# Attention over 16 images: the loop over pairs of images written out image by image

**Profiler page.** The page is one execution under the profiler, slowest core; times in us unless marked ns, Lnnn a source line. Parts: engine busy times, 40 slices in busy tenths (PEclk is TensorE's granted clock), DMA queues, the critical chain, the costliest instruction groups (busy, mean ns, idle before and its releaser), DMA issues. The chain is left out here.

```text
span 2126.7 us, 39735 instructions
## 1 busy us (share of the span) xinstructions
PE 1889.8 (89%) x12215; PEld 1303.6 (61%) x12215; DVE 1308.4 (62%) x4064; ACT 985.2 (46%) x1714; POOL 824.2 (39%) x1169
## 2 busy tenths in 40 slices
PE   6999999868998889888989860999999999999996
PEld 3676666642443434333434430898898888988985
DVE  3556666538777777787777827455555555454543
ACT  1454455514555555555555530544544454454430
POOL 2455555552333333333333322144434443444432
PEclk9999999978999999988989985999999999999997
DMA  2366555773543344444444312133423333333266
GB/s 66 102 219 214 197 197 197 247 247 83 137 122 110 110 121 127 112 127 110 110 118 139 103 50 96 33 61 67 90 43 82 67 71 60 65 69 66 41 157 209
DMA packets 181668, 246.92 MB, mean 116 GB/s; under 512 B 29197, under 2 KB 144406, under 8 KB 175383
## 3 DMA queue, kind: packets, MB, share of 16 engines
q1 hardware_dynamic: 155604, 210.74, 32.0%
q0 software_dynamic: 24576, 33.57, 9.5%
q10 hardware_dynamic: 1348, 0.93, 0.1%
HBM read 127.20 MB, written 117.44 MB: 115 GB/s over the span
## 5 line engine op out<-in xcount | busy, mean ns | idle before, releaser
L1088 DVE CUSTOM_DVE_ANT_0 sums_seen<-s_ps,future 128x512 bf16<-128x512 f32 (+3 forms) x1024 | 454.0, 487 | 140.8 <-PE s_ps L918 121.5
L1066 ACT ACTIVATE prob<-s_ps 128x512 f32<-128x512 f32 x640 | 363.9, 599 | 332.8 <-PE s_ps L934 327.9
L1230 POOL TENSOR_SCALAR_AFFINE_SELECT prob<-prob 128x256 f32<-128x256 f32 (+1 forms) x640 | 231.6, 363 | 500.1 <-ACT prob L1066 490.1
L1466 PE MATMUL out_ps<-w_part,h_part 128*128 128x256 f32 x3072 | 365.7, 280 | 10.7 <-DVE out_part L1611 10.7
L1450 PE MATMUL h_ps<-exT_part,w_part 128*128 128x512 f32 x1536 | 362.6, 396 | 9.0 <-DVE exT_part L1566 6.9
L1410 POOL DMA_INDIRECT acc<-out,rows x128 | 205.9, 1608 | 417.5 <-DVE out L1614 314.5
L1466 PEld LDWEIGHTS out_ps<-w_part,h_part 128*128 128x128 f32 x3072 | 358.2, 189 | 12.1 <-DVE out_part L1611 12.1
L918 PE MATMUL s_ps<-k_stack,q_stack 96*128 96x512 bf16 (+3 forms) x1024 | 266.7, 324 | 91.3 <-DVE mx L1088 78.3
L1450 PEld LDWEIGHTS h_ps<-exT_part,w_part 128*128 128x128 f32 x1536 | 288.8, 190 | 71.8 <-DVE exT_part L1566 7.5
L1511 ACT ACTIVATE h_raw<-h_ps,b 128x512 f32<-128x512 f32 x256 | 176.3, 689 | 312.2 <-PE h_ps L1450 189.5
L1590 DVE TENSOR_TENSOR h_part<-h_raw,h_part 128x512 fp32r<-128x512 f32 x256 | 177.3, 693 | 198.1 <-ACT h_part L1511 198.1
(11 more groups left out here) (182 smaller groups left out, 2311.4 us busy)
## 6 DMA issues: line engine op xcount, KB each, us to landing
qk_dram<-qk_parts SPq DMA_DIRECT2D x64, 384.0 KB, 3.3
q_stack<-qk_dram SPq DMA_DIRECT2D x32, 768.0 KB, 6.3
k_stack<-qk_dram SPq DMA_DIRECT2D x32, 768.0 KB, 8.5
qk_dram<-qk_parts SPq DMA_DIRECT2D x64, 256.0 KB, 3.4
v_dram<-v_out SPq DMA_DIRECT2D x16, 1024.0 KB, 5.6
v<-v_dram SPq DMA_DIRECT2D x16, 1024.0 KB, 5.7
w_raw<-in_W SPq DMA_DIRECT2D x16, 1024.0 KB, 5.9
x_in<-in_x SPq DMA_DIRECT2D x16, 512.0 KB, 6.2
```

The costliest lines, as they stand in the source:

```text
L1066: nc.scalar.activation(prob[:, j % SLOTS, f, :], s2_ps[:, (j * FILLS + f) % 2, :], ACT.Exp, scale=DK ** -0.5).then_inc(s.e_done, 1)
L1088: last = nc.vector.tensor_tensor_reduce(spare[2 * x + n][:, 0:size], s1_ps[:, x, col:col + size], keep.future[:, N - size:N], 1.0, MASKED, ...
L1230: nc.gpsimd.affine_select(out=block, in_=block, compare_op=ALU.is_ge, fill=0.0, base=0, pattern=[[0, len(cols)], [1, P]][2 - len(block.sha ...
L1466: mm = pe.matmul(out_ps[:, i % 2, 0:C], h1[g % 2][a][:, f, i * P:(i + 1) * P], w2[c][:, f, :], start=(f == 0 and j == 0), stop=(f == FB - ...
```

**Old kernel.**

- median of three runs: 2127.64 us
- profiled execution: 2128.62 us
- its span: 2126.7 us
- TensorE busy: 1889.8 us (89%), 12215 matmuls
- VectorE busy: 1308.4 us (62%)
- ScalarE busy: 985.2 us (46%)
- GpSimd busy: 824.2 us (39%)
- row maxima (L1088, VectorE): 454.0 us, 1024 of 487 ns
- exponentials (L1066, ScalarE): 363.9 us, 640 of 599 ns
- instructions in all: 39735

**Task.**

```python
x = _L0_conv_ref(x, ...)              # non-local attention over each image, 16 images of 256 x 16 x 32
t = _to_tokens(x)                     # 16 images of 512 tokens x 256
t = t + _L1_attn_ref(_ln_t(t), ...)   # 16 heads of 16, causal, 512 tokens
t = t + _L1_ffn_ref(_ln_t(t), ...)    # 8 experts, each takes its top 128 tokens of each image
x = _from_tokens(t, x)

def _L1_attn_ref(x, w_qkv, b_qkv, w_out, b_out):
    ...
    scores = jnp.einsum('bhqd,bhkd->bhqk', q, k) * scale
    scores = jnp.where(causal, scores, -jnp.inf)
    attn_w = jax.nn.softmax(scores, axis=-1)
    attn = jnp.einsum('bhqk,bhkd->bhqd', attn_w, v)
    attn = attn.transpose(0, 2, 1, 3).reshape(B, T, C)
    return attn @ w_out + b_out
```

**Modification.**

`images` calls `step` for each of the 16 images with Python integers, so that every engine has the whole of attention as straight code without a loop, a branch or a register in its counts. The order of the work, the tiles and the waits stay as they are. `past(b, n)` was true for every image of the loop; it is now decided for each image, with the same result from image 2 on. The loops of projection and experts stay.

```diff
         def images(step, end):
 
             def all_of(eng):
-                for b in range(2):
+                for b in range(B):
                     for j in range(PAIRS):
-                        step(b, b, 1, j, True)
-                with eng.Fori(1, B // 2 - 1) as i:
-                    for slot in range(2):
-                        for j in range(PAIRS):
-                            step(2 * i + slot, slot, i + 1, j, True)
-                for b in range(B - 2, B):
-                    for j in range(PAIRS):
-                        step(b, b % 2, B // 2, j, b < B - 1)
+                        step(b, b % 2, b // 2 + 1, j, b < B - 1)
                 end()
             return all_of
```

**Effect.** The kernel now needs 1.2% less time.

The kernel after takes 2102.44 us (median of four runs, 2101.73 to 2102.95), the kernel before 2128.27 us beside it. The ratio is 0.9878, 95% interval 0.9865 to 0.9892: 26 us less. That is on the predicted side and inside the range (2101 to 2121), at its low end, and 8.6 us under the predicted 2111.

A forecast was written before the change was run, and what follows sets the result against it. VectorE and TensorE were taken to bound each other in attention, in a ring of two PSUM banks. The terms 13.9 + 3.5 - 2 + 1.5 gave about 17 us less, so 2111 us, range 2101 to 2121.

The forecast's parts named there:

- the five gaps lie on the path: Attention loop's back edges: VectorE's five gaps, 13.9 us in all, delay the end; TensorE stands still 2.62 us beside VectorE's 2.65.
- The price of one back edge: Attention loop on VectorE: 2.8 us gap plus 0.7 us slower clock, less 0.4 us waiting anyway, 3.1 us each.
- term for the slower clock: TensorE after each gap: matmuls take 0.63 instead of 0.38 us for some 3 us; 0.7 us per gap, 3.5 in all.
- The amount taken off: VectorE at the five back edges: without the gap it would still wait a little for TensorE; 2 us off in all.
- register arithmetic: Attention loop, ahead of the waits: it goes too, worth perhaps 1 or 2 us, since most hides in waits; 1.5 us summed.
- The check from the other side: Attention: image 1 to 2, mostly written out, 47.1 us against the loop's 49.06 each; 10 to 16 us gain after allowance.
- the strongest way to the other side: Attention's straight code must be fetched: one 2.8 us stop in each of twelve images adds 33 us, about 2145; slower: 0.04.

**Why the prediction was right, and by how much its terms were off.**

**The main cause.** About 20 of the 26 us come from five stops of VectorE that are gone, one at each back edge of its loop: 13.9 us in five gaps in the trace before, none in the one after. Each cost more than it lasted, because VectorE and TensorE bound each other in this stage and TensorE ran at half its clock for a while behind the gap. With the loop kept on VectorE alone, nearly all the loss was back (2123.7 us, ratio 0.9994), and with four idle operations put into the straight code at the same five places, a stop of 2.8 us each, 19.8 of the 26 us were back. The loop kept on TensorE alone gave 2099.7 us, on the other three engines 2101.2 us: no loss that can be measured. The rest of the gain lies in the images between the back edges and goes in part with VectorE's loop.

**That the five gaps lie on the path** was right. At the gap TensorE stood still for 2.6 us beside VectorE, and the images that contain one took 50.5 us on the mean, where they take 46.5 us as straight code.

**The price of one back edge was mis-sized, in its term for the slower clock.** The prediction put 2.8 us for the gap, 0.7 us for the slower clock behind it and took off 0.4 us, which VectorE would have waited for TensorE anyway: 3.1 us each, 15.4 in all. The runs give 4.0 us each, 20 in all: the five images with a back edge became 4.0 us shorter, and the five bare stops cost 19.8 us together. The amount taken off was about right: at the start of image 4, where the gap was, VectorE waits 0.34 us after the change. The slower clock was put at less than half of what it cost. It was to last some 3 us per gap with matmuls of 0.63 for 0.38 us, which by itself is 1.2 us and not 0.7. At image 4 it cost 1.5 us, and behind the five gaps together TensorE ran 24 us at 1.2 GHz. The mean granted clock in the five images was 0.90 before and is 0.94 after.

**The images between the back edges were mis-sized more.** The prediction gave register arithmetic 1.5 us in all and nothing else to these images. The six of them in the loop's stretch became 1.2 us shorter each, 7.4 us in all. The low clock explains little of that: the mean granted clock of five of the six is the same before and after, and of the sixth 0.93 and 0.96. With the loop kept on VectorE alone they were 0.7 us longer than in the straight code; where VectorE ran two passes of six images, the ten images with computed counts and no back edge were 0.34 us longer; with the bare stops they were 0.05 us longer. So a part goes with VectorE's loop and not with the stops. Register arithmetic is the candidate, and no run has it alone. The rest, 0.6 us an image, appears only where all the engines keep their loops and stays open; the intervals of the ratios are 3 us wide or more to either side, and the images' lengths come from one execution of each kernel.

**The check from the other side** pointed low, too. It took the stretch from image 1 to image 2, 47.1 us, for what an image without a loop takes. After the change the same stretch took 45.5 us. Its last two pairs of heads had been in the loop, but the runs don't put the difference down to that: the stretch took 45.5 us at a granted clock of 0.96 also where VectorE had its two long passes, and 46.9 us at 0.93 where TensorE alone kept its loop. In all eight kernels its length goes with its granted clock: 45.3 to 45.5 us at 0.96, 46.6 to 47.1 us at 0.93. One image is a poor reference when the clock moves it by more than a microsecond, which times eleven is as much as the 10 to 16 us that were to be found.

**That more code might cost something** was the strongest way to the other side. It was priced at one stop of 2.8 us in each of twelve images. It didn't happen: from 590 to 1160 us VectorE has 0.4 us of idle time without a releaser, in one place, though no instruction there is used twice.

**What to carry to other kernels.**

At the seams of a loop, look for the idle time "issue" on each engine by itself. If an engine stalls there and is in the ring that sets the pace, its loop is worth writing out; here the others could keep theirs. Price a short stop of an engine in such a ring above its length, here 4.0 us for a stop of 2.8, as TensorE's granted clock fell behind it. A loop of one pass can't stand in for "registers without a branch", as the compiler made constants of it here; two long passes can. And compare images one by one, those with the seam and those without: the total alone would have hidden that a quarter of the gain lay between the seams.

**What the runs showed of the hardware.**

A taken back edge doesn't cost the same everywhere. The branch itself took 0.06 us on VectorE and 0.2 us on TensorE in the loop of attention, yet VectorE's next operation came 2.65 to 2.85 us late and TensorE's didn't. In the loop of the experts, which the change leaves alone, it is the other way round: there TensorE stalls, and VectorE doesn't. Branches of the two loops in the kernel before (shortest, median and longest ns), then TensorE behind the back edge of the experts' loop:

```profile
L830 PEldq COMPARE_BRANCH  x6: 83/215/231, 670.5 to 1162.0; - x6
...
L830 DVEq COMPARE_BRANCH  x6: 55/63/74, 670.7 to 1162.2; - x6
```

```profile
L1338 PEldq COMPARE_BRANCH  x2: 83/1982/3882, 1717.1 to 1905.6; - x2
```

```profile
1721.24 3.94 PE L1450 MATMUL h_ps<-exT_part,w_part 128*128 128x512 f32 x16 [2.10 <-issue]
```

The experts' loop goes back once: that branch took 3.88 us, and the one that leaves the loop 0.08 us.

The instructions that the trace has between two branches of an engine sort these cases by the length of the body. VectorE: 172 in projection and 342 in the experts without a stall, 550 in attention with one. TensorE, matmuls and weight loads included: 806 and 1427 without, 2548 with a branch of 3.9 us. ScalarE, GpSimd and SyncE have 195, 248 and 122 in attention.

The Trainium skill, page "Runtime: NRT & Kernel Launch", section "Instruction fetch mechanics", says that an engine holds 512 instructions (TensorE 2048), that code is brought in one block after the other, and that a taken branch to a target outside of what is held waits for it to be fetched. All six bodies of VectorE and TensorE fall on the side that the page would have them. VectorE's body of six images, three times as long, stalled too (3.06 us).

The traces support it from another side. They list DMA packets of a kind "instruction", and there is at least one in every stall. Behind VectorE's branch in attention it begins 1.0 to 1.3 us later at all eleven back edges: five in the kernel before, five with VectorE's loop kept, one with its two passes. Behind TensorE's branch in the experts' loop it begins 1.5 us later. Behind VectorE's branches in projection, where nothing stalls, none begins within 5 us. The packets between VectorE's branch at 768.14 us and its next operation, then those in TensorE's stall:

```profile
q14 instruction: 1, 0.01, 0.7%
```

```profile
q8 instruction: 1, 0.02, 1.4%
```

Such packets come elsewhere too, so one alone would say little; eleven at the same distance from the branch say that code is moved in these stalls. That the engine waits for this fetch is the page's explanation; no run here changed the length of a body across such a bound while all else stayed.
